# Degree products of the attention over 64 equal columns of ones, and new orders of the work on four engines

### What does this kernel compute?

```python
X = leaky_relu(x @ W_lin + b_lin)
q, k = leaky_relu(x @ W_q), leaky_relu(x @ W_k)
A = adj * sigmoid(q @ k.T * 128 ** -0.5)
d = sum(A, axis=-1)
dinv = where(isinf(d ** -0.5), 0, d ** -0.5)
x = layernorm(x + (dinv[:, None] * A * dinv[None, :]) @ X)
```

### What was edited?

Each block of the degree products is multiplied by 64 equal columns of ones, and the 64 result columns in PSUM are equal; VectorE reads the first of each. The parts of the second graph stand beside each other in the bank, as before, and VectorE adds them. The ones come from ONER, a tile that other products use already, so the tile ONES, its memset and a wait are gone. Beside this the steps of ScalarE, VectorE, TensorE and GpSimd stand in other orders; no step is added or taken away. In the list of TensorE, which is the last one here, `linear` comes later in both graphs and `kept_warm` stands at other places. The reorderings of the first layer are left out below.

```diff
+DEG_COLS = 64
...
-        ONES = sb("ONES", [P, 1])
...
-            Q.memset(ONES[:, :], 1.0)
...
             def attention_degree(g):
                 dve.wait_ge(ev["wdeg_done"], sum(degree_parts(h) for h in range(g + 1)))
-                V.tensor_reduce(D[g][:, 0, :], NMR[g][:, 0:degree_parts(g) * C].rearrange("p (j c) -> p c j", c=C),
+                sums = NMR[g][:, 0:degree_parts(g) * C * DEG_COLS].rearrange("p (j c w) -> p w c j", c=C, w=DEG_COLS)[:, 0]
+                V.tensor_reduce(D[g][:, 0, :], sums,
                                 mybir.AxisListType.X, ALU.add).then_inc(ev["d_kept"], 1)
...
                     rows = ASUM[g]
                 pe.wait_ge(ev["xact_ready"], g + 1)
-                pe.wait_ge(s_pad_set, 1 + 4 * G + 1)
                 for c in range(C):
-                    at = part * C + c
-                    last = mm(NMR[g][:, at:at + 1], cols(rows, c), ONES[:, :], start=True, stop=True)
+                    at = (part * C + c) * DEG_COLS
+                    last = mm(NMR[g][:, at:at + DEG_COLS], cols(rows, c), ONER[:, 0:DEG_COLS].bitcast(F32), start=True, stop=True)
                 last.then_inc(ev["wdeg_done"], 1)
 
...
             summed_messages(1)
             convolved(1)
+            reset_gate(1)
             update_gate(1)
             kept_gate(1)
-            reset_gate(1)
             first_norm_by_features(0, 0)
             first_norm_by_features(0, 1)
             new_state(1, 0)
+            new_state(1, 1)
             queries(0)
-            new_state(1, 1)
-            linear(0)
             keys(0, 0)
             keys(0, 1)
             sigmoids(0, 0)
...
             first_norm_by_features(1, 0)
             first_norm_by_features(1, 1)
             sigmoids(0, 3)
+            queries(1)
             keys(1, 0)
             keys(1, 1)
-            queries(1)
+            linear(0)
             sigmoids(1, 0)
             sigmoids(1, 1)
             sigmoids(1, 2)
             scaled_attention(0, 0)
+            sigmoids(1, 3)
             scaled_attention(0, 1)
-            sigmoids(1, 3)
             linear(1)
             exp_and_log_tables()
+            artanh_log(0, 0, 2)
             scaled_attention(1, 0)
             scaled_attention(1, 1)
-            artanh_log(0, 0, 2)
             artanh_log(0, 2, 4)
...
             first_norm(1, 0)
+            masked_attention(0, 0)
             first_norm(1, 1)
-            masked_attention(0, 0)
             masked_attention(0, 1)
             masked_attention(0, 2)
             masked_attention(0, 3)
+            masked_attention(1, 0)
             attention_degree(0)
-            masked_attention(1, 0)
             attention_scale(0, 0)
             masked_attention(1, 1)
             attention_scale(0, 1)
...
             tangent_series(0, 0, 2)
             attention_scale(1, 1)
             first_residual(0, 1)
+            tangent_scale(0, 0, 2)
             first_residual_stats(0, 1)
-            tangent_scale(0, 0, 2)
             norm_moments(1, 0, 1)
-            second_norm_shift(0, 0)
             tangent(0, 0)
             first_residual(1, 0)
             tangent_factor(0, 2, 4)
+            tangent_series(0, 2, 4)
+            first_residual(1, 1)
             first_residual_stats(1, 0)
-            first_residual(1, 1)
+            first_residual_stats(1, 1)
             norm_moments(1, 1, 0)
-            first_residual_stats(1, 1)
             norm_moments(1, 1, 1)
-            tangent_series(0, 2, 4)
             tangent_scale(0, 2, 4)
+            tangent(0, 1)
+            second_norm_shift(0, 0)
...
-            new_of_conv(1)
             queries(0)
-            linear(0)
             keys(0)
             state_by_nodes(1, 0)
             state_by_nodes(1, 1)
...
             first_norm_by_features(1, 0)
             first_norm_by_features(1, 1)
             attention(0, 3)
+            queries(1)
             keys(1)
-            queries(1)
-            linear(1)
+            linear(0)
             attention(1, 0)
             attention(1, 1)
             attention_degree(0, 0)
             attention(1, 2)
             attention(1, 3)
+            linear(1)
             attended(0, 0, 0)
             attended(0, 0, 1)
             attention_degree(1, 0)
...
             attended(1, 0, 1)
             attended(1, 1, 0)
             attended(1, 1, 1)
-            kept_warm(2)
-            kept_warm(2)
             supports(0, 0, 0)
             supports(0, 1, 0)
             kept_warm(2)
+            kept_warm(2)
+            kept_warm(2)
             supports(0, 0, 1)
+            supports(0, 1, 1)
             kept_warm(2)
-            supports(0, 1, 1)
             kept_warm(2)
             kept_warm(2)
             supports(1, 0, 0)
             supports(1, 0, 1)
-            kept_warm(2)
             supports(1, 1, 0)
             supports(1, 1, 1)
-            last_aggregation(0, 1, 0)
+            kept_warm(2)
             last_aggregation(0, 0, 0)
             last_aggregation(0, 0, 1)
+            last_aggregation(0, 1, 0)
             last_aggregation(0, 1, 1)
             last_aggregation(0, 0, 2)
+            last_aggregation(0, 1, 2)
             last_aggregation(0, 0, 3)
-            last_aggregation(0, 1, 2)
             last_aggregation(0, 1, 3)
             last_linear(0, 0)
```

More of the change, by code:

```diff
@@ L432, in _ @@
             batch_norms()
+            gate_biases()
+            masked_weights(1, 2)
+            plain_weights()
             rest_of_gate_weights()
-            plain_weights()
-            masked_weights(1, 2)
+            masked_weights(1, 3)
             own_loops(0)
-            masked_weights(1, 3)
-            gate_biases()
             kept_state(0)
@@ L458, in _ @@
             norm_power(0, 0)
+            norm_power(0, 1)
             degree_power(0, 0)
-            norm_power(0, 1)
             degree_power(0, 1)
@@ L629, in _ @@
             leading_x(1, 1)
+            leading_sum_weights(0)
             first_conv(0)
-            leading_sum_weights(0)
             leading_sum_weights(1)
             first_conv(1)
+            squares(0)
             leading_even_weights()
-            squares(0)
             parts(0)
             squares(1)
+            parts(1)
             messages(0)
             messages(1)
-            parts(1)
             exps(0, 0)
@@ L645, in _ @@
             exps(1, 0)
-            leading_gate_weights()
             exps(1, 1)
             exps(1, 2)
+            exps(1, 3)
+            leading_gate_weights()
             summed_messages(0)
-            exps(1, 3)
+            sigmoid_and_tanh_tables()
             convolved(0)
-            sigmoid_and_tanh_tables()
             reset_gate(0)
@@ L694, in _ @@
             artanh_log(1, 0, 4)
+            support_norms(0, 1)
             sigmoid_and_tanh_tables()
-            support_norms(0, 1)
             support_tanh(0, 0)
@@ L701, in _ @@
             second_norm(1, 0)
+            support_norms(1, 1)
             support_tanh(1, 0)
-            support_norms(1, 1)
             third_norm(0, 0)
@@ L711, in _ @@
             third_norm(0, 1)
+            last_sums(1, 0)
             third_norm(1, 0)
-            last_sums(1, 0)
-            third_norm(1, 1)
             last_linear(1, 0)
             last_sums(1, 1)
+            third_norm(1, 1)
             last_linear(1, 1)
@@ L1048, in _ @@
                 V.memset(X1T[g][96:P, :], 1.0)
+            first_weights()
             rest_of_x(0, 0)
-            first_weights()
             rest_of_x(0, 1)
-            split_biases()
             rest_of_x(1, 0)
             rest_of_x(1, 1)
+            split_biases()
+            rest_of_sum_weights(0)
             sum_of_h1(0)
             leading_sum(0)
-            rest_of_sum_weights(0)
             rest_of_sum(0)
             rest_of_sum_weights(1)
+            sum_of_h1(1)
             even_difference()
-            sum_of_h1(1)
             leading_sum(1)
             rest_of_sum(1)
+            rest_of_h1(0)
             rest_of_even_weights()
-            rest_of_h1(0)
             stacked(0)
             rest_of_h1(1)
+            stacked(1)
             odd_difference()
-            stacked(1)
-            conv_part(0)
             leading_odd_weights()
+            rest_of_odd_weights()
             masked_weights(0, 0)
-            rest_of_odd_weights()
             masked_weights(0, 1)
@@ L1076, in _ @@
             masked_weights(0, 3)
+            masked_weights(1, 0)
             rest_of_messages(0)
-            masked_weights(1, 0)
+            conv_part(0)
             masked_weights(1, 1)
@@ L1082, in _ @@
             reset(0)
+            conv_part(1)
             new_input(0, 0)
@@ L1085, in _ @@
             gated(0, 0)
-            conv_part(1)
+            rest_of_messages(1)
+            conv_residual(1)
             gated(0, 1)
-            conv_residual(1)
-            rest_of_messages(1)
             first_norm_stats(0, 0)
+            rest_of_conv(1)
```

(79 more changed lines are left out.)

### Where does the old version spend its time?

How to read it: one execution, slowest core, us unless ns; L and a number is a source line. 1 busy time by engine, 2 the same in 40 slices (tenths; PEclk the granted TensorE clock), 3 DMA queues, 4 the chain that set the end, 5 groups by cost and what they waited for, 6 DMA issues and landing times.

```text
span 106.8 us, 1873 instructions; the slowest of 8 cores (105.3 to 106.8 us)
## 1 busy us (share of the span) xinstructions
PE 98.0 (92%) x573; PEld 79.5 (74%) x573; DVE 74.3 (70%) x268; ACT 57.1 (53%) x128; POOL 49.7 (47%) x84
## 2 busy tenths in 40 slices
PE   6999999999999999999999999799999899899800
PEld 5788999899488876688754355689998888789600
DVE  3356999995039223996699803776789779898991
ACT  4148899593040954256675744944130395759610
POOL 7600000009998004038404794976133399990561
PEclk9999999999999999999999999995799999999985
DMA  2699999500000000000000000000000000000123
GB/s 79 109 291 305 284 333 306 205 0 0 0 0 9 0 0 0 0 0 3 3 0 6 0 0 0 0 0 0 0 3 6 0 0 0 0 0 0 38 63 98
DMA packets 3757, 5.72 MB, mean 54 GB/s; under 512 B 290, under 2 KB 1828, under 8 KB 3748
## 3 DMA queue, kind: packets, MB, share of 16 engines
q1 hardware_dynamic: 3748, 5.61, 17.7%
HBM read 5.09 MB, written 0.52 MB: 53 GB/s over the span
## 4 chain that ended last, share of the span: by engine, by line
PE 64%; POOL 15%; DVE 8%; DMA 4%; issue 3%; ACT 2%; SPq 1%; POOLq 1%; DVEq 0%
PE PS_CONV L1222 12%; PE PS_D L1216 10%; PE PS_D L1317 6%; PE PS_K L1222 5%; PE PS_D L1240 5%; DMA X_IN<-in_xT 4%; POOL T L416 4%; POOL LATE L376 3%; PE PS_K L1216 3%; PE PS_K L1413 3%; POOL DIS L408 3%; PE PS_CONV L1413 2%; POOL SD L397 2%; POOL SD L392 2%; PE PS_D L1428 2%
## 5 line engine op out<-in xcount | busy, mean ns | idle before, releaser
L381 POOL TENSOR_TENSOR WL<-LATE,WH 128x1152 fp32r<-128x1152 f32 x1 | 4.0, 4037 | 18.8 <-ACT WH L504 18.8
L1222 PE MATMUL PS_CONV<-H1H,WH 128*128 128x256 f32 x36 | 10.9, 303 | 0.0
L392 POOL TENSOR_TENSOR SD<-MV,POW 128x2 f32<-128x2 f32 x8 | 5.9, 746 | 9.4 <-DVE MV L788 9.4
L1222 PE MATMUL PS_CONV<-H1H,WL 128*128 128x256 f32 x36 | 10.1, 281 | 0.0
L1222 PE MATMUL PS_CONV<-H1L,WH 128*128 128x256 f32 x36 | 10.1, 281 | 0.0
L1229 PE MATMUL PS_D<-ONER 128*128 128x512 f32 x23 | 8.6, 497 | 0.0
L1317 PE MATMUL PS_D<-A,MSG 128*128 128x512 f32 x16 | 7.5, 592 | 0.0
L1222 PEld LDWEIGHTS PS_CONV<-H1L,WH 128*128 128x128 f32 x36 | 6.8, 188 | 0.7 <-issue 0.5
L1222 PEld LDWEIGHTS PS_CONV<-H1H,WH 128*128 128x128 f32 x36 | 6.8, 189 | 0.6 <-issue 0.5
L402 POOL TENSOR_TENSOR SD<-MV,POW 128x4 f32<-128x4 f32 (+1 forms) x3 | 3.8, 1255 | 7.1 <-DVE MV L795 7.1
L893 DVE TENSOR_TENSOR A<-A,ADJ 128x512 f32<-128x512 f32 x8 | 6.3, 806 | 1.0 <-ACT A L584 1.0
(11 more groups left out here) (248 smaller groups left out, 316.0 us busy)
## 6 DMA issues: line engine op xcount, KB each, us to landing
ADJ<-in_adjT SPq DMA_DIRECT2D x2, 1024.0 KB, 12.3
LATE<-in_even SPq DMA_DIRECT2D x1, 576.0 KB, 7.3
LATE<-in_gates SPq DMA_DIRECT2D x1, 576.0 KB, 11.9
LATE<-in_odd SPq DMA_DIRECT2D x2, 256.0 KB, 5.4
out<-OUT SPq DMA_DIRECT2D x3, 128.0 KB, 1.8
X_IN<-in_xT SPq DMA_DIRECT2D x2, 128.0 KB, 3.4
X_IN<-in_xT SPq DMA_DIRECT2D x1, 256.0 KB, 5.0
WF<-in_plain SPq DMA_DIRECT2D x1, 256.0 KB, 13.2
```

Source lines behind the costliest of these rows:

```text
L392: Q.tensor_tensor(SD[g][:, layer, 1, of_half(half)], MV[g][:, layer, 2, of_half(half)], POW[:, 1, 0:2], ALU.pow).then_inc(ev[f"ln{layer}_r ...
L1222: last = mm(out, w[:, at_col + k * P:at_col + (k + 1) * P], h[:, k:k + PH], start=(k == 0 and i == 0), stop=(k == count - 1 and i == 2))
```

### How fast was the old version?

| what | before |
|---|---|
| time, median of 3 runs | 109.56 us (109.52 to 119.79) |
| profiled execution: time | 108.73 us |
| profiled execution: span of its slowest core | 106.8 us |
| spans of the 8 cores | 105.3 to 106.8 us |
| PE busy | 98.0 us (92%) |
| PEld busy | 79.5 us (74%) |
| DVE busy | 74.3 us (70%) |
| ACT busy | 57.1 us (53%) |
| POOL busy | 49.7 us (47%) |
| chain of waits: PE, POOL, DVE | 64%, 15%, 8% |

### What was predicted before the run?

The prediction took a chain of waits nearly unbroken through TensorE from 6 to 80 us, then VectorE and GpSimd, as the bound. 109.56 us less 0.9 us for the clock, orders zero, gave 108.66 us; it predicted 108.6 us, range 107.0 to 110.0 us.

### What happened to the run time?

Slower: a run takes 8.4% more time than it did.

The changed kernel took 118.17 us (median of 4 runs, 117.96 to 118.59), beside 109.54 us for the kernel before. The ratio is 1.084, with a 95% interval from 1.078 to 1.089; it is taken over the executions counted as fast, and the two medians themselves give 1.079. That is outside the predicted range and on the slower side. The number can't be understood without one fact: in each of six executions of the changed kernel two or four cores ran at a lower granted clock (a mean of 0.82 or 0.83 over the span), while of the four runs of the kernel before only the one of 119.79 us was of that height.

What follows compares the result with a forecast made beforehand.

Steps and rivals of the forecast that it cites:

- Where the change acts and what bounds it there: Behind the one-column degree products the clock falls to 1.2 GHz; sixteen aggregation products take 3.11 us instead of 1.80 us.
- The 64 columns cost nothing and hold the clock: At the degree products, 64 columns should add no time and, by more activity ahead of the fall, hold the clock.
- The size of that: 0.9 us: Of 1.31 us at the aggregation, about 0.9 us reaches the end, by the gap between core 2 and core 1.
- The orders count as zero: Orders before 66 us mostly exchange work of a TensorE that is full anyway; counted as zero, with some spread.
- 109.56 - 0.9: The sum for the whole kernel: 109.56 us less 0.9 us for the held clock gives 108.66 us.
- Its rival on the slower side: Later first-graph linear product idles TensorE about 1.80 us before first aggregation; low clock stays, 111.4 us; no separate chance given.

Runs made afterwards that it cites:

- the single execution of 126.06 us: The kernel before with only the 64 columns of ones added, all orders as before: its profiled execution, 126.06 us; its others took 109.17, 108.60 and 109.10 us.

### Why was the prediction wrong?

The main cause of the measured 118.17 us is the granted clock. It was 0.81 on two or four of the eight cores in each execution, in the traced one from about 10 us to the end, and such a core needs 116 us where the others need 105 us in the same execution. The slowest core makes the time, so one such pair is enough.

The change is not needed for it. Counted over the first timing and the two later occasions on which both kernels were timed, the kernel before had such cores in 12 of 24 executions (1 of 5, 7 of 7, 4 of 12), the changed kernel in 9 of 17 (6 of 6, 3 of 5, 0 of 6). The 1 of 5 is the run of 119.79 us, told by its time, as its clocks are not on record. The first timing set the changed kernel with the low clock against the kernel before mostly without it; on both later occasions the kernel before had it more often. Whether the change made it more frequent at the first timing is not shown. Like against like, without such cores, the changed kernel took 107.29 us against 109.29 us on one chip (ratio 0.982, interval 0.980 to 0.985). With such cores it took 118.23 to 118.60 us (two low cores) against 119.21 to 120.51 us (four or six) on another. What makes a pair fall, and why so often on one occasion and never on the next, is left open. Ahead of the fall TensorE was busy all the time from 8 to 10 us on a core that fell and on one that did not. A kernel with constant operands in the taps never met the condition, so it tells nothing about the load.

Point by point:

- **Where the change acts and what bounds it there.** The prediction said that right behind the one-column degree products the granted clock falls to 0.50, and that this costs 1.31 us on the path of such a core. This was right. With all new orders but one column, ten of 48 cores had that stretch (told by a mean clock of 0.967 to 0.973; the two of them that were traced show it), and in one of them sixteen aggregation products took 2.81 us instead of 1.79 us. On the three such cores of the kernel before, the first two blocks of sixteen behind the degree products took 4.89, 4.90 and 4.90 us together, where two at full clock take 3.60 us: 1.3 us each time.
- **The 64 columns cost nothing and hold the clock.** Right. With the new orders, the first graph's eight degree products took 0.94 to 0.97 us with 64 columns and 0.92 or 0.93 us with one, over the cores of three executions; together with the two products behind them it was 1.87 us against 1.88 us on one core of each. None of the changed kernel's 112 cores outside the low clock, over all three occasions, had the 0.50 stretch; in the kernel before, on one chip, 27 of 88 had it. On a further chip, counted on cores 4 to 7, none of 28 cores had it in two kernels with 64 columns and 17 of 68 in three with one. The kernel before with the 64 columns alone took 109.10 us there without the low clock, against 110.36 us.
- **The size of that: 0.9 us.** Too small. With the orders kept, one column took 108.52 us and 64 columns 107.29 us, 1.23 us less. The prediction took the gap between two cores of one execution. Over 27 and 61 cores of the kernel before, the median spans are 107.1 us with the stretch and 105.8 us without, 1.3 us apart, so the whole price reached the end. And though only one core in three or five has it, nearly every execution has one such core among its eight, and that core sets the time.
- **The orders count as zero.** Wrong by about 0.8 us. With the orders alone the kernel took 108.52 us against 109.29 us (ratio 0.993, interval 0.990 to 0.995), and the median of cores at full clock fell from 105.8 us to 105.05 us. "A TensorE that is full anyway" was no reason, as its waits show. In the trace of the kernel before it waits 0.7 us for ScalarE ahead of the first aggregation and 0.2 us for VectorE in the degree products, on each of the eight cores; with the new orders, with one column or with 64, no core does. The start of its list matters too. With the first fourteen steps put back, the median of cores at full clock was 105.9 us against 105.1 us for the changed kernel beside it, and TensorE waited 0.3 us for VectorE ahead of the first tap products on all eight cores and 0.2 to 0.7 us for the bias on six, which the changed kernel beside it did on none. But the new orders also bring waits of 0.6 us and 0.2 us elsewhere, so the 0.8 us is not accounted for piece by piece.
- **The step that failed.** The sum started from 109.56 us and moved it by what the change does, "109.56 - 0.9", as if the clock outside the one stretch were given. It was not: one of the three times of the kernel before was 119.79 us, which the prediction passed over, and its range of 107.0 to 110.0 us had no room for it. In its place the runs showed a clock of 0.81 on some cores, worth 11 us of their span, that either kernel can have. Its rival on the slower side was a wait of 1.80 us at the first aggregation. That did not come: on core 4 of the changed kernel the list of TensorE's waits between 60 and 75 us is empty, where the same core of the kernel before has two entries (us in total, times, longest):

```profile
PE PS_K L1240 <- ACT LATE L579: 0.7, 1, 0.7
PE PS_D L1428 <- DVE A L893: 0.2, 1, 0.2
```

### What carries over to other kernels?

Read the granted clock and the span of every core before you read a ratio. If a few cores of one execution take 10% longer for the same program, compare executions alike in that, and run both kernels again elsewhere before you look for a cause in the diff. Where the slowest of eight cores sets the time, something that strikes one core in five strikes nearly every run; taking it away is worth its full price, not a fifth. Here eight products with a weight load each took 0.92 or 0.93 us with one column and 0.94 to 0.97 us with 64, and the wider ones kept TensorE's clock up. So measure a product of few columns with more of them: it may cost next to nothing.

### What did the runs show of the hardware?

- The granted clock has more levels than the two between 2.4 GHz and 1.2 GHz. It was 0.81 to the end on pairs of cores (0 and 1, 2 and 3, 4 and 5, 6 and 7, in changing choice, up to three pairs at once). In the single execution of 126.06 us the mean was 0.76 on seven cores and 0.85 on one; the traced stretches behind 40 us have 0.75 on core 2.
- On one chip 0.81 did not last: in the trace with the orders alone it came twice on cores 0 to 3 and went away both times with TensorE still busy, while cores 4 to 7 kept 1.00 from 5 to 32 us and from 60 to 76 us. The first time on core 2:

```profile
10.00:15.00 5.00, 5.00 (x38) 4.69 (x37) 4.87 (x11) 4.06 (x8) 0.00 (x0) 1.00 0.96 297
15.00:20.00 5.00, 5.00 (x41) 5.00 (x40) 4.88 (x7) 3.73 (x7) 0.00 (x0) 0.85 0.93 309
20.00:25.00 5.00, 5.00 (x33) 4.65 (x32) 4.93 (x9) 3.43 (x7) 0.00 (x0) 0.84 0.07 28
55.00:60.00 5.00, 4.77 (x17) 2.17 (x16) 4.59 (x16) 3.12 (x7) 1.36 (x2) 1.00 0.00 0
...
```

- A clock lower by 19% (0.81) lengthened 36 tap products in the chain of waits from 4.28 us (the changed kernel on the third chip) to 4.80 us (core 3 of its first profile), 12%, and the span of the core by 10%.
